# A four-block sequence kernel: the graph softmax is divided by its sums on DVE instead of on POOL

## The chip, the cores and the metric

One core of a Trainium2 chip. The metric is the device time of one execution in microseconds, the median over runs. Engines: PE is TensorE (PEld its weight loads), DVE is VectorE, ACT is ScalarE, POOL is GpSimd, SP is SyncE, which here only issues DMAs.

## The reference, cut to what matters

Sixteen items of 256 tokens by 256 features go through four blocks in turn: a low-rank block with a gelu, a graph attention, a transformer block (attention with an exact softmax, then an MLP) and a linear attention. The change touches the graph attention alone:

```python
for d in range(2):
    A = adj_f if d == 0 else jnp.swapaxes(adj_f, 1, 2)
    A = A[:, :, :NONGT, :]                       # NONGT = 20 neighbours
    aff = jnp.einsum('bnhd,bmhd->bnhm', qh, kh) * (1.0 / np.sqrt(dh))
    aff = jnp.where(mask, aff, NEG) + label_bias[:, :, None, :]
    w = jax.nn.softmax(aff, axis=-1)             # over the 20 neighbours
    out_t = jnp.einsum('bnhm,bmf->bnhf', w, kv)
```

For each item and each half of 128 tokens that softmax has 2 directions x 16 heads = 32 groups of 20 scores per token. The sums and reciprocals of the 32 groups are one number each per token.

## The kernel before

Weights stay in SBUF. The sixteen items run through a software pipeline of three stages: **F** (low-rank block, graph attention, and the queries and keys of the attention), **A** (the transformer block) and **L** (the linear attention). In one pass the program works on stage A of item i, stage L of item i-1 and stage F of item i+1. There are 18 passes with work in them: the first has F alone, the second A and F, the next 14 have all three, then one has A and L and the last L alone. (The adjacency and x of the following item are loaded by SP at the end of a pass, part N.)

Each engine has a list of steps written out by hand (`ORDER`), with the stage ahead of the colon; `K` steps are dummy matmuls that run only when F or L is alone, `M` steps compute modulation parameters in the first pass alone, and `G` is stage F under another letter. An engine works its list in order, so a step that waits holds up all behind it on that engine. Waits are on semaphores that count the named operations of each group (`dve_gat.at(s, it, "r0")` is "DVE has done r0 of the graph attention for this item"). The parts of the lists around the change:

```
PE   ... A:ot F:s1 A:yt L:lqt A:wo F:t0 A:n1 L:lc F:t1 L:ly A:n1b F:pv A:h0 A:h1 ...
DVE  ... L:lv F:r0 L:ls A:ot F:s1 M:mod A:wo F:r1 A:n1 L:lc A:n1b L:ly ...
ACT  ... F:s0 A:p3 L:lkt A:yt F:s1 L:lqt F:t0 A:n1 F:t1 A:n1b ...
POOL F:low F:parq F:parf G:r0 A:para A:xb1 L:parl A:xb2 G:r1 L:xb3
```

What these steps are, with the names that the rows show:

- `s0`, `s1` (token halves 0 and 1): PE makes the scores into FB; DVE masks them into `S` (L1231), adds the bias (L1234), takes the maximum (L1236) and subtracts it (L1238); ACT takes the exponential into `PR` (L955).
- `r0`, `r1` on DVE: sums of `PR` into `sm_f` (L1243), reciprocals into `ri_f` (L1245).
- `r0`, `r1` on POOL: `PR` times `ri_f`, in place (L548). These are the operations that move.
- `t0`, `t1`: PE transposes `PR` (L732), ACT copies the result to `big_f` (L961). `pv`: the graph values.
- `L:ls` on DVE: sums and reciprocals of the linear attention (L1374, L1376, L1378). `A:ot` on DVE: reciprocal `ri_a` (L1329) and the division of the attention's output into `big_a` (L1331), which PE transposes (`yt`) and ACT copies, and PE multiplies (`wo`); DVE then forms x3 (L1277, `x_<-SS`).
- `A:n1`, `A:n1b`: x3 is transposed on PE, DVE takes its statistics (L1262 to L1266), ACT the reciprocal root (L966, L968), DVE normalises it to `xn_a` (L1272), PE transposes it back (L588, `SS<-ident,xn_a`), ACT scales it to `xm_a`, and `h0` starts the MLP.
- POOL's others: `xb1`, `xb2`, `xb3` are additions of 128x512 (L529; `xb3` writes `lout`), `para`, `parl`, `parq`, `parf` copy a few parameters of the item, `low` copies three pieces of 128x32. `parf` of the first item waits for the modulations that DVE makes in `M:mod`.

Of the kernel before, what the change touches and what calls it, by code (L numbers as in the profile page):

```python
# [8 lines left out]
ALU = mybir.AluOpType  # L9
# [4 lines left out]
P = 128  # L14
C = D // P
TT = T // P
H = 16
# [3 lines left out]
M = 20  # L21
# [32 lines left out]
        L:lqt F:t0 A:n1 F:t1 A:n1b L:ly A:gelu A:h0 L:n3b L:tanh A:exp F:n0 A:gelu A:h1 A:h2 A:h3 F:n0b F:q F:rq F:k  # L54
    '''.split(),
    "POOL": '''
        F:low F:parq F:parf G:r0 A:para A:xb1 L:parl A:xb2 G:r1 L:xb3
    '''.split(),
    "SP": '''
        A:stack A:neg0 N:x A:neg1 L:store N:adj  # L60
# [90 lines left out]
def build(nc, x_in, cond_in, adj_in, w_in, v_in, r_in, s_in, low_in, out):  # L151
    ctx = ExitStack()
    with ctx:
        def sb(name, shape, dt=F32):
            return ctx.enter_context(nc.sbuf_tensor(name, shape, dt))

        def sem(name):
            return ctx.enter_context(nc.semaphore(name))

        def progress(name, names):  # L160
            return Progress(sem(name), names.split())
# [31 lines left out]
        zq = sb("zq", [P, C, T])  # L193
        x1 = sb("x1_", [P, C, T])
        x2 = sb("x2_", [P, C, T])
# [5 lines left out]
        sf = graph[:, 2272:2784].rearrange("p (c t) -> p c t", c=C)  # L201
        kbd = graph[:, 2784:3424].rearrange("p (g h m) -> p g h m", h=HC, m=M)
        gq1 = zq
        S = sb("S", [P, TT, 2 * H, M])
        kb = sb("kb", [P, 2 * C, M])
# [5 lines left out]
        ri_f = sb("ri_f", [P, TT, 2 * H])  # L211
        PR = sb("PR", [P, TT, 2 * H, MP])
        vbd = sb("vbd", [P, 8, 4 * DH])
# [18 lines left out]
        xb1 = sb("xb1", [P, C, T])  # L232
        xb2 = sb("xb2", [P, C, T])
# [81 lines left out]
            return sm, it * (SLOTS * n) + (s + 1 - back) * n  # L315

        pool_f = progress("pool_f", "down up0 up1 qry par")
        pool_g = progress("pool_g", "p0 p1")
        pool_a = progress("pool_a", "par xb1 xb2")
        pool_l = progress("pool_l", "par xb3")  # L320
        pe_low = progress("pe_low", "bb y1 y2 z x1")
# [2 lines left out]
        dve_adj = progress("dve_adj", "cond adjw vb mask neg bias")  # L324
        pe_gat = progress("pe_gat", "sum self q0 k q1 v s0 s1 t0 t1 pv")
        act_gat = progress("act_gat", "e0 e1 t0 t1")
        dve_gat = progress("dve_gat", "zq sf q0 kb kbd q1 vbd m0 a0 x0 d0 s0 r0 m1 a1 x1 d1 s1 r1 o0 o1 x2")
        pe_ln = [progress(f"pe_ln{i}", "in back" if i < 3 else "back") for i in range(4)]
        act_ln = [progress(f"act_ln{i}", "ln rstd xm") for i in range(4)]
        dve_ln = [progress(f"dve_ln{i}", "s0 s1 mv xn0 xn1") for i in range(4)]  # L330
# [26 lines left out]
        def each(name, stage, n):  # L357
            return {f"{name}{i}": (lambda it, s, i=i: stage(it, s, i)) for i in range(n)}
# [12 lines left out]
        def run(engine, order, stages):  # L371
            last = PAIRS - 1
            phase(order, stages, None, None, None, (0, 0))
            phase(order, stages, None, None, (0, 0), (0, 1))
            phase(order, stages, (0, 0), None, (0, 1), (1, 0))
            for it in range(last - 1):
                phase(order, stages, (it, 1), (it, 0), (it + 1, 0), (it + 1, 1))
                phase(order, stages, (it + 1, 0), (it, 1), (it + 1, 1), (it + 2, 0))
            phase(order, stages, (last - 1, 1), (last - 1, 0), (last, 0), (last, 1))
            phase(order, stages, (last, 0), (last - 1, 1), (last, 1), None)  # L380
            phase(order, stages, (last, 1), (last, 0), None, None)
            phase(order, stages, None, (last, 1), None, None)
# [80 lines left out]

        @block.gpsimd
        def _(pool):
            for p in (pool_f, pool_g, pool_a, pool_l):
                p.begin(pool)

            pool.memset(eps_c[:, :], EPS).then_inc(*const.inc("eps"))
# [73 lines left out]
                pool.wait_ge(*count(stored, it, s, 16))  # L543
                shifted(lout, x4, par_l[:, GB3 - AFF:GB3 - AFF + C]).then_inc(*pool_l.inc("xb3"))

            def gat_norm(it, s, t):
                pool.wait_ge(*dve_gat.at(s, it, f"r{t}"))
                pool.tensor_tensor(PR[:, t, :, 0:M], PR[:, t, :, 0:M],  # L548
                                   ri_f[:, t, :].unsqueeze(2).to_broadcast([P, 2 * H, M]), ALU.mult)\
                    .then_inc(*pool_g.inc(f"p{t}"))  # L550

            run(pool, ORDER["POOL"], {
                "low": low, "xb1": shift_1, "xb2": shift_2, "xb3": shift_3, **each("r", gat_norm, TT),
                "parq": par_query, "parf": par_first, "para": par_second, "parl": par_third})

        @block.tensor
        def _(pe):
# [168 lines left out]
                last.then_inc(*pe_gat.inc(f"s{t}"))  # L726

            def gat_turn(it, s, t):
                pe.wait_ge(*pool_g.at(s, it, f"p{t}"))
                pe.wait_ge(*(dve_gat.at(s, it, "m1") if t == 0 else act_gat.at(s, it, "t0")))  # L730
                for g in range(8):
                    last = pe.transpose(FB[:, g // 4, g % 4 * P:(g % 4 + 1) * P],  # L732
                                        PR[:, t, 4 * g:4 * g + 4, :].rearrange("p h m -> p (h m)"), ident[:, :])
                last.then_inc(*pe_gat.inc(f"t{t}"))
# [153 lines left out]
            def lin_out(it, s):  # L888
# [7 lines left out]
                "sum": gat_sum, "self": gat_self,  # L896
                "gq0": gat_query_0, "gk": gat_keys, "gq1": gat_query_1, "gv": gat_vals,
                **each("s", gat_scores, TT), **each("t", gat_turn, TT), "pv": gat_values,
                "n0": lambda it, s: norm_in(0, FB[:, 1, :], x2, dve_gat.at(s, it, "x2")),
                "n0b": lambda it, s: norm_back(it, s, 0, FB[:, 0, :], nf.xn),  # L900
# [169 lines left out]
        def _(dve):  # L1070
# [170 lines left out]
            def gat_sums(it, s, t):  # L1241
                dve.wait_ge(*act_gat.at(s, it, f"e{t}"))
                dve.tensor_reduce(sm_f[:, t, :], PR[:, t, :, 0:M], AX, ALU.add).then_inc(*dve_gat.inc(f"s{t}"))  # L1243
                dve.wait_ge(*dve_gat.at(s, it, f"s{t}"))
                dve.reciprocal(ri_f[:, t, :], sm_f[:, t, :]).then_inc(*dve_gat.inc(f"r{t}"))  # L1245

            def gat_out(it, s):
                dve.wait_ge(*pe_gat.at(s, it, "pv"))
                for c in range(C):
                    dve.scalar_tensor_tensor(out=zq[:, c, :], in0=FB[:, 0, c * T:(c + 1) * T],  # L1250
                                             scalar=vec("gbout")[:, c:c + 1], in1=sf[:, c, :],
                                             op0=ALU.add, op1=ALU.add).then_inc(*dve_gat.inc(f"o{c}"))
                dve.wait_ge(*dve_gat.at(s, it, "o1"))
                dve.wait_ge(*pool_a.prev(s, it, "xb1"))
                dve.scalar_tensor_tensor(out=x2[:, :, :], in0=zq[:, :, :], scalar=0.0, in1=x1[:, :, :],
                                         op0=ALU.max, op1=ALU.add).then_inc(*dve_gat.inc("x2"))
# [147 lines left out]
            def lin_out(it, s):  # L1404
# [6 lines left out]
                "gq0": lambda it, s: gat_query(it, s, 0, gq), "gk": gat_keys,  # L1411
                "gq1": lambda it, s: gat_query(it, s, 1, gq1), "gv": gat_vals,
                **each("s", gat_soft, TT), **each("r", gat_sums, TT), "pv": gat_out,
                "n0": lambda it, s: moments(it, s, 0, nf, FB[:, 1, :], pe_ln[0].at(s, it, "in")),
                "n0b": lambda it, s: normalise(it, s, 0, nf, FB[:, 1, :]),
# [81 lines left out]
```

## Time and profile before

| | |
|---|---|
| median of 3 runs | 1284.17 us (1282.99 to 1285.06) |
| profiled execution, its own time | 1290.57 us |
| its span | 1288.8 us |
| one pass with all three stages | 72.43 us |
| busy: PE, DVE, ACT, POOL | 92%, 67%, 43%, 9% |
| granted TensorE clock, mean | 0.979 of full speed |

Passes with all three stages are alike to a few hundredths of a microsecond, so one of them stands for 14; a time inside such a pass is read at the pass from about 313 us to 385 us. Busy shares are averages over the span; what a pass costs is read from the chain of waits, the work that ended last followed back to what released it.

### The profile page before, as it was taken

Reading aid. Unit: us, or ns where it says so; the run is one execution under the profiler, and the core shown is the slowest. Engines: PE = TensorE matmul, PEld = TensorE weight load, DVE = VectorE, ACT = ScalarE, POOL = GpSimd, SP = SyncE. Lnnn points to the kernel's source line nnn. Section 1 sums busy time; section 2 is a strip of 40 time slices with the busy share of each in tenths; the row PEclk is TensorE's granted clock in tenths of the full one; section 3 lists DMA queues with packets and bytes.
Section 4 is the critical chain, followed back from the end, with each engine's and each line's share of the span. In section 5 each row is a group of like instructions: output and inputs, shape, how many; then the busy total and the mean of one; then the engine's idle time right before and its main releaser. Section 6 shows DMA issues by size and latency. Waiting matters only on the chain.

```text
span 1288.8 us, 20150 instructions
## 1 busy us (share of the span) xinstructions
PE 1179.6 (92%) x8054; PEld 909.0 (71%) x8054; DVE 868.6 (67%) x1744; ACT 549.9 (43%) x916; POOL 112.7 (9%) x213
## 2 busy tenths in 40 slices
PE   5868899999999999999999999999999999998888
PEld 2655677767786777767786777767787777777576
DVE  2546578595958688595958688595958688694532
ACT  1022526345353526355353526355353526354342
POOL 1010102020010202020010202020010202010010
PEclk9978999999999999999999999999999999999898
DMA  9503030302203030302113030402114030502000
GB/s 378 213 6 87 5 83 2 96 10 69 37 31 75 1 105 2 96 10 68 38 31 75 1 105 2 96 10 67 39 31 75 1 105 2 96 2 59 24 9 9
DMA packets 49074, 72.49 MB, mean 56 GB/s; under 512 B 8259, under 2 KB 37587, under 8 KB 48083
## 3 DMA queue, kind: packets, MB, share of 16 engines
q1 hardware_dynamic: 48980, 71.21, 20.5%
q8 instruction: 63, 1.03, 0.3%
q14 instruction: 31, 0.25, 0.1%
HBM read 54.12 MB, written 16.79 MB: 55 GB/s over the span
## 4 chain that ended last, share of the span: by engine, by line
PE 62%; DVE 23%; ACT 7%; POOL 3%; issue 2%; DMA 2%; SPq 1%; DVEq 0%; POOLq 0%; ACTq 0%
PE SS L562 18%; PE FB L562 15%; PE VB L562 14%; PE LB L562 8%; DVE mx_ L1314 6%; DVE x_ L1277 2%; DMA W<-in_low 2%; POOL PR L548 2%; PE FB L732 2%; PE LB L588 1%; ACT L1054 1%; ACT probs L1010 1%; DVE xn_l L1272 1%; PE SS L588 1%; DVE S L1234 1%
## 5 line engine op out<-in xcount | busy, mean ns | idle before, releaser
L1010 ACT ACTIVATE probs<-SS 128x1024 f32<-128x1024 f32 x128 | 124.5, 1030 | 191.4 <-PE SS L562 191.4
L562 PE MATMUL SS<-stack 98*128 98x256 bf16 (+1 forms) x1024 | 149.5, 279 | 19.7 <-DVE mx_ L1314 8.2
L1314 DVE TENSOR_REDUCE mx_<-SS 128x4 f32<-128x1024 f32 x128 | 147.9, 1210 | 3.6 <-PE SS L562 3.6
L562 PEld LDWEIGHTS SS<-stack 98*128 98x128 bf16 (+1 forms) x1024 | 91.8, 99 | 67.2 <-ACT probs L1010 20.5
L562 PE MATMUL SS<-xm_a,W 128*128 128x256 f32 x512 | 117.4, 382 | 1.1 <-ACT xm_a L973 1.1
L562 PE MATMUL VB<-big_a,W 128*128 128x256 f32 x512 | 115.6, 379 | 0.0
L562 PEld LDWEIGHTS SS<-xm_a,W 128*128 128x128 f32 x512 | 94.7, 190 | 18.7 <-issue 5.8
L562 PEld LDWEIGHTS VB<-big_a,W 128*128 128x128 f32 x512 | 96.1, 190 | 12.4
L548 POOL TENSOR_TENSOR PR<-PR,ri_f 128x640 f32<-128x640 f32 x32 | 40.6, 1269 | 701.2 <-DVE ri_f L1245 700.1
L1286 DVE TENSOR_SCALAR big_f<-FB,V 128x256 f32<-128x256 f32 x64 | 27.9, 479 | 104.1 <-PE FB L562 104.1
L562 PE MATMUL FB<-graph,W 128*128 128x256 f32 (+1 forms) x512 | 90.8, 321 | 1.0 <-DVE graph L1191 1.0
L562 PEld LDWEIGHTS FB<-graph,W 128*128 128x128 f32 x512 | 77.3, 192 | 8.3 <-DVE graph L1191 1.4
L562 PE MATMUL VB<-probs,vp 128*32 128x256 f32 x1024 | 65.4, 384 | 0.5 <-ACT probs L1010 0.5
L562 PE MATMUL LB<-W,xm_l 128*128 128x256 f32 x256 | 62.5, 388 | 1.6 <-ACT xm_l L973 1.1
L562 PE MATMUL FB<-xm_f,W 128*128 128x256 f32 x256 | 58.5, 382 | 0.4 <-ACT xm_f L973 0.4
L732 PE MATMUL FB<-ident,PR 128*128 128x128 f32 x256 | 35.5, 284 | 23.7 <-POOL PR L548 23.7
L1026 ACT ACTIVATE big_a<-SS,V 128x256 f32<-128x256 f32 x128 | 50.1, 478 | 11.8 <-PE SS L562 11.6
L562 PEld LDWEIGHTS FB<-xm_f,W 128*128 128x128 f32 x256 | 49.0, 192 | 7.5 <-issue 0.9
L562 PEld LDWEIGHTS LB<-W,xm_l 128*128 128x128 f32 x256 | 48.3, 195 | 8.4 <-ACT xm_l L973 1.3
L562 PE MATMUL VB<-ident 128*128 128x256 bf16 x320 | 51.0, 284 | 0.3 <-DVE vp L1308 0.3
L955 ACT ACTIVATE PR<-S 128x640 f32<-128x640 f32 x32 | 23.6, 738 | 63.8 <-DVE S L1238 63.8
L732 PEld LDWEIGHTS FB<-ident,PR 128*128 128x128 f32 x256 | 30.0, 146 | 28.5 <-POOL PR L548 26.9
(226 smaller groups left out, 2156.3 us busy)
## 6 DMA issues: line engine op xcount, KB each, us to landing
stack<-scr SPq DMA_DIRECT2D x256, 64.0 KB, 3.1
scr<-part SPq DMA_DIRECT2D x96, 128.0 KB, 1.9
stack<-scr SPq DMA_DIRECT2D x64, 128.0 KB, 3.2
graph<-in_adj SPq DMA_DIRECT2D x16, 440.0 KB, 3.5
W<-in_low SPq DMA_DIRECT2D x2, 2048.0 KB, 19.4
x<-in_x SPq DMA_DIRECT2D x16, 256.0 KB, 2.7
W<-in_w SPq DMA_DIRECT2D x1, 4096.0 KB, 16.6
out_x<-lout SPq DMA_DIRECT2D x16, 256.0 KB, 2.1
```

Source lines behind the costliest of these rows:

```text
L548: pool.tensor_tensor(PR[:, t, :, 0:M], PR[:, t, :, 0:M], ri_f[:, t, :].unsqueeze(2).to_broadcast([P, 2 * H, M]), ALU.mult)\
L562: return pe.matmul(out_, lhsT, rhs, start=start, stop=stop)
L588: last = pe.transpose(bank[:, c * T + t * P:c * T + (t + 1) * P], src[:, t, c * P:(c + 1) * P], ident[:, :])
L732: last = pe.transpose(FB[:, g // 4, g % 4 * P:(g % 4 + 1) * P], PR[:, t, 4 * g:4 * g + 4, :].rearrange("p h m -> p (h m)"), ident[:, :])
L955: act.activation(PR[:, t, :, 0:M], S[:, t, :, :], ACT.Exp).then_inc(*act_gat.inc(f"e{t}"))
L1010: act.activation(probs[:, u % 4, :, :].rearrange("p a t -> p (a t)"), SS[:, u % 2, :], ACT.Exp)\
L1026: last = act.activation(hid[:, m, :], AB[(i + 2) % 4][:, k * T:(k + 1) * T], ACT.Gelu, bias=vec("mb1")[:, m:m + 1])
L1054: "exp": lambda it, s: act.preload_act_table_set("natural_log_exp_and_others"),
L1234: dve.tensor_tensor(scores, scores, heads(bias), ALU.add).then_inc(*dve_gat.inc(f"a{t}"))
L1277: last = dve.scalar_tensor_tensor(out=dst[:, c, :], in0=bank[:, c * T:(c + 1) * T], scalar=gate[:, c:c + 1], in1=base[:, c, :], op0=ALU.mu ...
L1286: last = dve.tensor_scalar(qk[:, k, c, :], FB[:, k, c * T:(c + 1) * T], vec(b)[:, c:c + 1], 1.0 / DH if k == 0 else 1.0, ALU.add, ALU.mult)
L1314: dve.tensor_reduce(mx2[:, :, 2 * u:2 * u + 2].rearrange("p t k -> p k t"), SS[:, u % 2, :].rearrange("p (k t n) -> p k t n", k=2, t=TT), ...
```

## The change

POOL no longer has steps `r0` and `r1`. DVE multiplies `PR` by `ri_f` itself, in both halves, right behind the reciprocal and with a wait on it; PE's `t0` and `t1` wait for DVE's `p0` and `p1` instead of POOL's. Nothing else moves: POOL's list keeps its other steps in order.

```diff
     "POOL": '''
-        F:low F:parq F:parf G:r0 A:para A:xb1 L:parl A:xb2 G:r1 L:xb3
+        F:low F:parq F:parf A:para A:xb1 L:parl A:xb2 L:xb3
     '''.split(),
...
-        pool_g = progress("pool_g", "p0 p1")
...
-        dve_gat = progress("dve_gat", "zq sf q0 kb kbd q1 vbd m0 a0 x0 d0 s0 r0 m1 a1 x1 d1 s1 r1 o0 o1 x2")
+        dve_gat = progress("dve_gat", "zq sf q0 kb kbd q1 vbd m0 a0 x0 d0 s0 r0 p0 m1 a1 x1 d1 s1 r1 p1 o0 o1 x2")
...
-            def gat_norm(it, s, t):
-                pool.wait_ge(*dve_gat.at(s, it, f"r{t}"))
-                pool.tensor_tensor(PR[:, t, :, 0:M], PR[:, t, :, 0:M],
-                                   ri_f[:, t, :].unsqueeze(2).to_broadcast([P, 2 * H, M]), ALU.mult)\
-                    .then_inc(*pool_g.inc(f"p{t}"))
...
             def gat_turn(it, s, t):
-                pe.wait_ge(*pool_g.at(s, it, f"p{t}"))
+                pe.wait_ge(*dve_gat.at(s, it, f"p{t}"))
...
                 dve.reciprocal(ri_f[:, t, :], sm_f[:, t, :]).then_inc(*dve_gat.inc(f"r{t}"))
+                dve.wait_ge(*dve_gat.at(s, it, f"r{t}"))
+                dve.tensor_tensor(PR[:, t, :, 0:M], PR[:, t, :, 0:M],
+                                  ri_f[:, t, :].unsqueeze(2).to_broadcast([P, 2 * H, M]), ALU.mult)\
+                    .then_inc(*dve_gat.inc(f"p{t}"))
```

## Rows read from the trace of the kernel before

**Rows 1.** Page, busy us (share of the span) xinstructions of each engine.

```profile
PE 1179.6 (92%) x8054; PEld 909.0 (71%) x8054; DVE 868.6 (67%) x1744; ACT 549.9 (43%) x916; POOL 112.7 (9%) x213
```

**Rows 2.** Chain of waits, one full pass: start us, us, what.

```profile
351.26 0.36 DVE ri_a L1329
...
351.65 0.70 DVE big_a L1331
...
355.85 0.89 DVE x_ L1277 x2
...
357.93 1.27 POOL PR L548
...
359.24 1.09 PE FB L732 x8
...
363.59 3.65 PE SS L562 x16
```

**Rows 3.** DVE's timeline, same pass: start us, us, instruction.

```profile
349.95 0.35 DVE L1245 RECIPROCAL ri_f<-sm_f 128x32 f32<-128x32 f32 x1
350.22 0.63 DVE L1374 TENSOR_REDUCE sm_l<-q 128x32 f32<-128x512 f32 x1
...
357.49 0.35 DVE L1245 RECIPROCAL ri_f<-sm_f 128x32 f32<-128x32 f32 x1
357.76 0.69 DVE L1262 BATCH_NORM_STATS2 stats_a<-SS 128x6 f32<-128x256 f32 x2
...
359.39 0.99 DVE L1272 TENSOR_SCALAR xn_a<-SS,mv_a,rstd_a 128x256 f32<-128x256 f32 x2
```

**Rows 4.** Timeline of POOL and PE, same pass.

```profile
356.81 1.04 POOL L529 TENSOR_TENSOR xb<-x_,par_a 128x512 f32<-128x512 f32 x1 [3.76 <-DVE x_ L1277]
...
359.14 1.04 POOL L529 TENSOR_TENSOR lout<-x_,par_l 128x512 f32<-128x512 f32 x1
...
361.06 0.60 PE L588 MATMUL SS<-ident,xn_a 128*128 128x128 f32 x4
```

**Rows 5.** Lines of POOL (page) and DVE (ns min/median/max) of the same shape.

```profile
L548 POOL TENSOR_TENSOR PR<-PR,ri_f 128x640 f32<-128x640 f32 x32 | 40.6, 1269 | 701.2 <-DVE ri_f L1245 700.1
...
L1234 DVE TENSOR_TENSOR S<-S,bias x32: 824/825/909, 58.9 to 1150.0; 128x640 f32<-128x640 f32 x32
```

**Rows 6.** Timelines of DVE and POOL, second pass and the pass without F.

```profile
136.06 1.04 POOL L529 TENSOR_TENSOR xb<-x_,par_a 128x512 f32<-128x512 f32 x1
...
136.87 0.91 DVE L1234 TENSOR_TENSOR S<-S,bias 128x640 f32<-128x640 f32 x1
...
1182.42 0.69 DVE L1300 TENSOR_TENSOR big_f<-big_f,part 128x512 f32<-128x512 f32 x1
...
1182.64 1.37 POOL L529 TENSOR_TENSOR xb<-x_,par_a 128x512 f32<-128x512 f32 x1
...
1226.62 1.04 POOL L529 TENSOR_TENSOR xb<-x_,par_a 128x512 f32<-128x512 f32 x1 [42.48 <-DVE x_ L1277]
1227.62 1.04 POOL L529 TENSOR_TENSOR lout<-x_,par_l 128x512 f32<-128x512 f32 x1
```

**Rows 7.** Timeline of all engines, first pass (F alone).

```profile
69.30 0.19 POOL L515 COPY par_f<-par_all 128x4 f32<-128x4 f32 x1 [37.64 <-DVE par_all L1142]
...
69.99 0.35 DVE L1245 RECIPROCAL ri_f<-sm_f 128x32 f32<-128x32 f32 x1
70.77 1.97 PE L732 MATMUL FB<-ident,PR 128*128 128x128 f32 x8 [9.16 <-POOL PR L548]
...
75.09 1.60 PE L732 MATMUL FB<-ident,PR 128*128 128x128 f32 x8
```

**Rows 8.** PE in the second pass, and two stretches (columns: PE, PEld, DVE, ACT, POOL busy, clock, DMA).

```profile
142.91 1.09 PE L732 MATMUL FB<-ident,PR 128*128 128x128 f32 x8 [1.80 <-POOL PR L548]
...
145.00:146.00 1.00, 0.89 (x4) 0.54 (x6) 0.00 (x0) 0.98 (x4) 0.00 (x0) 0.50 0.00 0
...
1228.00:1230.00 2.00, 1.18 (x10) 0.97 (x8) 1.86 (x8) 0.50 (x2) 0.65 (x1) 1.00 0.01 4
```

More of the change, by code:

```diff
@@ L465, in _ @@
         def _(pool):
-            for p in (pool_f, pool_g, pool_a, pool_l):
+            for p in (pool_f, pool_a, pool_l):
                 p.begin(pool)
@@ L544, in shift_3 @@
                 shifted(lout, x4, par_l[:, GB3 - AFF:GB3 - AFF + C]).then_inc(*pool_l.inc("xb3"))
-            def gat_norm(it, s, t):
-                pool.wait_ge(*dve_gat.at(s, it, f"r{t}"))
-                pool.tensor_tensor(PR[:, t, :, 0:M], PR[:, t, :, 0:M],
-                                   ri_f[:, t, :].unsqueeze(2).to_broadcast([P, 2 * H, M]), ALU.mult)\
-                    .then_inc(*pool_g.inc(f"p{t}"))
             run(pool, ORDER["POOL"], {
-                "low": low, "xb1": shift_1, "xb2": shift_2, "xb3": shift_3, **each("r", gat_norm, TT),
+                "low": low, "xb1": shift_1, "xb2": shift_2, "xb3": shift_3,
                 "parq": par_query, "parf": par_first, "para": par_second, "parl": par_third})
```

## The prediction

> **What bounds the kernel now.** I read the page first. PE is busy 92% of the span, DVE 67%, POOL 9% [rows 1], which suggests that POOL's 1.27 us multiplications are cheap and that DVE has room. The share says nothing about the place of the change, so I went to the chain of waits. In a full pass it runs on PE alone for long stretches, but around the graph softmax it hops: DVE's `ri_a` and `big_a`, PE and ACT, x3 on DVE at 355.85, then POOL's second `PR` at 357.93, then PE's `t1` at 359.24. From there PE has hardly a gap, with `h0`, `h1` at 363.59 and on to the MLP's end [rows 2]. So both places that get a new DVE instruction, in front of `big_a` and right behind x3, lie on the path; and POOL's first multiplication, which this chain does not touch, was hidden. The last view was DVE's and POOL's timelines side by side, to see what meets what.
>
> **Cost of the new instruction.** No DVE multiplication of `PR` by `ri_f` is in the trace. Its nearest relative is the bias addition: 128x640, f32, both inputs in SBUF, one of them broadcast. Its median is 825 ns, its shortest 824, its longest 909, against 1269 ns for the POOL instruction [rows 5]. I take 0.82 us; the ends are 0.82 and 0.91. It must wait for the reciprocal it reads. Such a wait costs about 0.03 us: `ri_a` starts at 351.26, lasts 0.36, and its reader starts at 351.65 [rows 2]. Two instructions that don't depend on each other overlap by 0.08: the reciprocal lasts 0.35, its follower starts 0.27 behind it [rows 3]. So an inserted multiplication starts 0.39 behind the reciprocal's start, its follower 0.74 later, and the follower is late by 0.39 + 0.74 - 0.27 = 0.86 us.
>
> **First half (p0), full pass.** Queued behind p0 on DVE are `L:ls` and `A:ot`. They run without a hole from 350.22 to `big_a` at 351.65 [rows 2, 3], so `big_a` is 0.86 late, and so are PE's `yt`, ACT's copy, `wo` and x3. Nothing there is early enough to absorb it: the chain has these steps one behind the other. POOL's p0, 1.27 us, was hidden (`t0` runs only behind `wo`), so removing it gives nothing back. Cost: +0.86.
>
> **Second half (p1), full pass.** Count from x3's start, X (355.85 before). The second reciprocal starts at X+1.64 [rows 3], so DVE's multiplication could start at X+2.03 and end at X+2.85. POOL's started at X+2.08 and ended at X+3.35, because it came behind `xb2` on POOL and was slower. So `t1` alone would gain 0.5. But queued behind p1 on DVE is `A:n1`: the statistics started at X+1.91 [rows 3] and now start at X+2.77, 0.86 late. Normalisation follows: `xn_a` ended at 360.38, X+4.53 [rows 3], now X+5.39. PE's transpose of it started at 361.06, X+5.21, behind `t1` and `ly` [rows 4]; now it waits for `xn_a` and starts at X+5.43. The gain on `t1` turns into a wait, and net +0.22. Plain sum per full pass: 0.86 + 0.22 = 1.08 us.
>
> **What POOL does when its multiplication is gone.** Before, the order `xb2`, p1, `xb3` kept `xb3` away until 359.14, X+3.29 [rows 4]. Without p1, `xb3` follows `xb2` at once: in the pass without F, where POOL has no p1, they start 1.00 apart [rows 6]. With `xb2` at X+0.96 [rows 4], `xb3` runs from X+1.96 to X+3.00, and the new DVE instruction wants to start at X+2.03, 0.07 us behind it. What happens when such two meet is in the trace. The bias addition that took 909 ns instead of 825 is the one that started at 136.87 while POOL's `xb1` ran from 136.06 to 137.10: it ended as if it had started at 136.96, 0.14 before POOL's end. The other way round, POOL's addition at 1182.64 took 1.37 instead of 1.04, with DVE's two-input instruction running from 1182.42 [rows 6]. The one that starts later stands still until nearly the end of the other. DVE's p1 would then in effect start at X+2.86 and end at X+3.68, and everything behind it is 0.82 later still: statistics, `xn_a` at X+6.21, PE at X+6.25, 1.04 behind the X+5.21 of before. `t1` starts at X+3.73, and its copy on ACT is done ahead of `pv`. Sum per full pass: 0.86 + 1.04 = 1.90 us.
>
> The Trainium skill has this as a rule ("SBUF — State Buffer", Who interferes with whom): a DVE instruction with two SBUF inputs and a GpSimd instruction that reads SBUF share an interface, and the later one fully blocks. The two collisions of this trace agree. By a reading without that rule the pass would cost 1.08, with it 1.90.
>
> Whether POOL is ahead in earnest is the open point: a lead of 0.07 us, on an engine whose spans a profile gives only roughly. Both collisions fit equal delays from start to first read on the two engines (DVE released 0.14 before POOL's end; POOL 0.14 before DVE's), and X+0.96 and X+1.64 hold in every full pass to 0.01. I take POOL as first. p0 meets nothing: `para`, `xb1` and `parl`, which stood behind POOL's p0, now run right after x4, far earlier, as in the pass without F, where `xb1` was slowed by 0.33 and nobody waited [rows 6].
>
> **First pass.** Here the change gains. POOL was held in `parf` until 69.30 for the modulations, so p0 waited although its reciprocal was long done, and PE's `t0` started at 70.77 after 9.16 us idle and `t1` at 75.09 [rows 7], both slow. Now `t0` can run early, and `t1` waits for p1: reciprocal at 69.99 + 0.86, multiplication from 71.24 to 72.06, `t1` at 72.1, 3.0 earlier. At full clock `pv` gains 3.4, at half clock about 1.3. I take -2.8.
>
> **Second pass.** No L, so no `xb3` and no collision. `ri_a` waited for PE there, so of p0's 0.86 about 0.3 is felt; p1 adds its 0.86 on `xn_a`, of which `pv`, held up by the late `t1` before, had some 0.3 to spare. My estimate is +0.85, and it hardly matters.
>
> **Sum.** 14 x 1.90 = 26.6; + 0.85 - 2.8 = +24.7 us. The profiled execution took 1290.57, so 1315.3 in its terms; it was 6.4 above the median of the runs, so 1284.2 + 24.7 = 1308.9 us. No DMA moves with the change.
>
> **Rivals.**
>
> *No collision (chance 0.28).* DVE reads first, or the meeting is harmless, and `xb3`, for which nobody waits, is the one delayed. 14 x 1.08 = 15.1; + 0.85 - 2.8 = +13.2: 1297.4 us. For it: the 0.07 us margin. Against it: both collisions on record.
>
> *Collision, and the clock falls too (0.10).* The new waits leave PE idle in pieces of 1.2, 0.3 and 0.4 us between x3 and `pv`. In the second pass, after 1.80 us idle ahead of `t1`, the granted clock stood at 0.50 at 145, the lower of its two levels [rows 8]; in the pass without F it stayed at 1.00 with PE busy 1.18 of 2.00 us [rows 8]. That pass is more like what is coming, so I expect no fall or few. At the low level eight transposes take 1.97 us instead of 1.09 [rows 7, 2], so a fall over some 3 us of PE's work costs about 1.4; if it hit half of the full passes, +10: 1319 us.
>
> *Not slower (0.06).* The delay of p0 and p1 would have to be absorbed somewhere between `big_a` and `h0`, by a slack that the chain does not show. The 14 full passes must then cost less than (2.8 - 0.85)/14 = 0.14 us each for the first pass's gain to outweigh them; with none, 1284.2 - 2.8 + 0.85 = 1282.2 us. Against it: PE waits for `big_a` and x3 in every pass.
>
> That leaves 0.56 for the forecast, whose own range is 1305 to 1312 (first pass -1.3 to -3.4, the instruction up to 0.91).
>
> **How the numbers follow.** The range takes in the plain rival and the forecast, with the clock's small effects: 1294 to 1314. About 0.2% (2.6 us) is what a measurement of this kernel tells from no change. Slower by more: 0.56 + 0.28 + 0.10 = 0.94. The last rival's 0.06 splits evenly around its 1282.2: faster 0.03, same 0.03.
>
> **What would show it.** DVE: two more instructions per item of about 0.82 us; the first-half one at 0.39 behind its reciprocal, `big_a` 0.86 later behind the first `ri_f`. The second-half one about 1.65 us long, or starting late, with `xb3` at X+1.96 beside it; if it is 0.82 long and `xb3` is the long one, the plain rival holds. Full pass 74.33 us instead of 72.43 (plain: 73.51). PE's wait ahead of `xn_a`'s transpose grows, named DVE. First pass: `t1` near 72.1. I would be wrong if DVE's own wait were cheaper than 0.86, or if a later stretch of the pass closed up.

## The result, and the profile after

The changed kernel takes 1317.36 us (median of 4 runs, 1316.58 to 1317.85), the kernel before 1284.29 us on the same chip (1282.99 to 1285.06): ratio 1.0253, 95% interval 1.0240 to 1.0266. It is 33 us slower. The forecast was 1308.9 us with a range of 1294 to 1314: right in its direction, too small by 8.5 us and outside its range. A second set of runs gave 1320.69 against 1285.88 us, ratio 1.0268 (1.0247 to 1.0288).

The page of the changed kernel, busy time of each engine, answers to [rows 1]: DVE has 34 us and 32 instructions more, POOL 21 us and 32 instructions less.

```profile
PE 1183.4 (90%) x8054; PEld 907.6 (69%) x8054; DVE 902.9 (69%) x1776; ACT 548.4 (42%) x916; POOL 91.6 (7%) x181
```

The chain of waits of one full pass of the changed kernel (start us, us, what), beside [rows 2]:

```profile
353.10 0.36 DVE ri_f L1238
...
353.48 0.82 DVE PR L1240
...
355.60 0.70 DVE big_a L1328
...
359.81 0.88 DVE x_ L1274 x2
...
361.83 1.65 DVE PR L1240
363.48 0.68 DVE stats_a L1259 x2
...
364.50 0.51 DVE lctx L1381 x2
...
365.05 1.16 PE LB L555 x8
366.20 0.60 PE SS L581 x4
```

Before, the reciprocal started at 349.95 and `big_a` at 351.65, 1.70 us later; now it is 2.50 us, with p0 between. Behind x3 (X = 359.81) the second multiplication starts at X+2.02 and lasts 1.65 us, twice what p0 takes. POOL is no longer in the chain; PE's path to the MLP runs over `lctx`, `ly` (`LB x8`) and the transpose. The chain takes up the transpose at 366.20; in PE's timeline it starts at 366.15, X+6.34, against X+5.21 in [rows 4].

POOL's timeline at the same place, changed kernel:

```profile
360.76 1.04 POOL L528 TENSOR_TENSOR xb<-x_,par_a 128x512 f32<-128x512 f32 x1 [42.72 <-DVE x_ L1274]
361.76 1.04 POOL L528 TENSOR_TENSOR lout<-x_,par_l 128x512 f32<-128x512 f32 x1
362.74 0.81 POOL L498 COPY down<-par_all 128x32 f32<-128x32 f32 x1
```

`xb3` starts at 361.76, 0.07 us ahead of p1 at 361.83, as forecast. p1 ends at 363.48; 0.82 us of work would then have begun at 362.66, 0.14 before `xb3`'s end at 362.80. The copy that follows on POOL, 0.21 us before the change, takes 0.81: now it stands still for DVE. This repeats in all 14 full passes: 14 of the 32 multiplications take 1.65 us, and POOL's lead is 0.06 or 0.07 us in each. The line of the multiplication in the changed kernel (ns min/median/max) shows both kinds:

```profile
L1240 DVE TENSOR_TENSOR PR<-PR,ri_f x32: 824/825/1653, 62.3 to 1181.8; 128x640 f32<-128x640 f32 x32
```

A pass is read best from one x3 to the next. Below, "pass" is that distance in the profiled execution. It was 72.43 or 72.44 us in 12 of the 13 between full passes before the change, and 72.47 in the last. It is 74.42 to 74.44 after it, except in two places: 75.88 and 75.67. The two have different causes. In the first, PE's clock fell. Two windows of 1 us of the changed kernel there (columns as in [rows 8]):

```profile
213.00:214.00 1.00, 0.77 (x7) 0.78 (x8) 0.97 (x5) 0.00 (x0) 0.66 (x4) 1.00 0.00 0
...
216.00:217.00 1.00, 1.00 (x7) 1.00 (x6) 0.31 (x1) 0.00 (x0) 0.00 (x0) 0.50 0.00 0
```

And PE's timeline there, x3 at 209.49:

```profile
213.23 1.09 PE L725 MATMUL FB<-ident,PR 128*128 128x128 f32 x8 [1.25 <-DVE PR L1240]
214.73 1.92 PE L555 MATMUL LB<-lctx,q3s 128*128 128x128 f32 x8 [0.41 <-DVE lctx L1381]
216.45 1.06 PE L581 MATMUL SS<-ident,xn_a 128*128 128x128 f32 x4
217.44 2.43 PE L555 MATMUL FB<-big_f,vbd 128*64 128x256 f32 x16
```

PE idles 1.25 us for p1 and 0.41 us for `lctx`, then the granted clock goes from 1.00 to 0.50 (2.4 to 1.2 GHz), and `ly` takes 1.92 instead of 1.16, the transpose 1.06 instead of 0.66. Where the clock stays up the same instructions stand at the same distances from x3, and nothing is lost.

In the second long pass, x3 at 508.66, the granted clock is 1.00 throughout. Here PE waits for transfers that land late, the longest waits being 0.78 us 49 us behind x3 and 0.78 us 60.5 us behind it:

```profile
557.67 0.61 PE L555 MATMUL SS<-stack 96*128 96x256 bf16 x4 [0.78 <-DMA stack<-scr]
569.19 1.05 PE L555 MATMUL SS<-stack 98*128 98x256 bf16 x8 [0.78 <-DMA stack<-nmx]
```

The pass without such delays reaches the last of these instructions 1.24 us sooner behind x3. So a long pass is read for both: below, a *fall* is a stretch with the clock at 0.50, a *late transfer* a wait of PE for a DMA with the clock up.

### The profile page after: what moved, and what is told of

Read it like the earlier page. It is cut to its first block, busy times and chain, and to the rows that moved or that the text cites. A ratio compares the mean times of both kernels' runs of the same rounds, so it can differ in the third digit from the quotient of the medians.

```text
span 1314.9 us, 20149 instructions
## 1 busy us (share of the span) xinstructions
PE 1183.4 (90%) x8054; PEld 907.6 (69%) x8054; DVE 902.9 (69%) x1776; ACT 548.4 (42%) x916; POOL 91.6 (7%) x181
## 4 chain that ended last, share of the span: by engine, by line
PE 58%; DVE 29%; ACT 6%; DMA 3%; issue 2%; SPq 2%; DVEq 0%; ACTq 0%
PE SS L555 17%; PE FB L555 14%; PE VB L555 13%; PE LB L555 8%; DVE mx_ L1311 7%; DVE PR L1240 3%; DVE x_ L1274 2%; DVE sm_f L1236 2%; DMA W<-in_low 2%; PE SS L581 2%; SPq L427 2%; PE LB L581 1%; ACT L1047 1%; ACT probs L1003 1%; DVE xn_l L1269 1%
## 5 line engine op out<-in xcount | busy, mean ns | idle before, releaser
L555 PE MATMUL SS<-stack 98*128 98x256 bf16 (+1 forms) x1024 | 146.7, 275 | 23.1 <-DVE mx_ L1311 8.9
L528 POOL TENSOR_TENSOR xb<-x_,par_a 128x512 f32<-128x512 f32 x32 | 38.2, 1192 | 692.0 <-DVE x_ L1274 690.7
```

The source lines that it names most:

```text
L528: return pool.tensor_tensor(dst[:, :, :], src[:, :, :], gb.unsqueeze(2).to_broadcast([P, C, T]), ALU.add)
L555: return pe.matmul(out_, lhsT, rhs, start=start, stop=stop)
```

## The experiments

Each was timed beside the kernel before, whose median in the three sets of runs was 1285.86, 1285.88 and 1285.44 us. Its single runs lie between 1281 and 1290 us, so a difference below some 2 us is read from the passes, not from the times.

**The kernel before again**

No edit. 

> The kernel before, once more, for a second profile. Theory 1 (clock): the profiled execution of before, 1290.57 us against a median near 1284.3, was an execution in which TensorE's clock stood low in more places than usual (25 to 29, 110 to 118, 145 to 148, around 1253 us of its span); then a second profile shows the same 72.43 us in the full passes, fewer or other low stretches at the ends, and a time of 1283 to 1286. Theory 2 (profiler): a profile costs this kernel some 6 us each time; then the second profiled execution is near 1290 again. Timed against before: no difference, within 0.2%.

1284.85 us (12 runs), ratio 0.9993 (0.9978 to 1.0009). The profiled execution took 1288.74 us, the slowest of the 12; its mean clock was 0.980, while the fastest, 1281.33 us, had 0.989. Over the 12 runs the time mostly follows the clock. Its passes are 72.43 or 72.44 us but for two, 72.58 and 72.62, both with late transfers. So neither theory is right as it stood: the two profiled executions of before (1290.57, 1288.74) are both at the slow end, but times of 1288.02 and 1288.61 occur beside them, and most profiled executions of the kernels below are not slow (that of the second half without the collision, 1290.31, is the fastest of its six). Where the surplus lies is seen beside the profiled execution of a kernel with the same full passes of 72.43 us (p0 early on POOL, below; 1281.64 us). The first profile of before is 4.0 us later at the second pass's x3 (139.51 against 135.47), which is in part that kernel's earlier start of `t0`. It loses 2.2 us from there to the last x3, nearly all in the two distances at the ends and not between full passes, and 2.6 us behind it. In all these places the clock of before is low in stretches. One of them, in its two profiles:

```profile
110.00:115.00 5.00, 5.00 (x28) 3.82 (x28) 3.51 (x3) 0.00 (x0) 0.00 (x0) 0.54 0.33 43
...
110.00:115.00 5.00, 5.00 (x25) 3.53 (x24) 3.97 (x4) 0.00 (x0) 0.00 (x0) 0.50 0.00 0
```

In the changed kernel's first profile the same stretch has the clock at 1.00:

```profile
110.00:115.00 5.00, 4.20 (x30) 3.28 (x29) 4.83 (x7) 0.00 (x0) 0.00 (x0) 1.00 0.00 1
```

**The collision taken away**

```diff
-        F:low F:parq F:parf A:para A:xb1 L:parl A:xb2 L:xb3
+        F:low F:parq F:parf A:para A:xb1 L:parl A:xb2 G:r1 L:xb3
...
+            def gat_apart(it, s):
+                pool.wait_ge(*dve_gat.at(s, it, "p1"))
```

> The changed kernel, with one wait more: POOL starts xb3 only when DVE has done p1, so that the two cannot meet. Theory 1 (the later of the two stands still): DVE's p1 is 0.82 us long instead of 1.65, a full pass falls from 74.42 to about 73.6 us, 14 x 0.82 = 11.5 us less than the changed kernel's 1317.4, about 1306. Rival (p1's 1.65 us has another cause, or PE's low clock makes the slowdown): p1 stays long, or the pass stays at 74.4 us, and the time stays within 3 us of 1317.

1303.09 us (1302.56 to 1304.64), ratio 1.0138 (1.0118 to 1.0159). In its DVE and POOL timeline p1 is short and `xb3` behind it:

```profile
359.97 0.82 DVE L1244 TENSOR_TENSOR PR<-PR,ri_f 128x640 f32<-128x640 f32 x1
...
360.88 1.04 POOL L528 TENSOR_TENSOR lout<-x_,par_l 128x512 f32<-128x512 f32 x1 [0.93 <-DVE PR L1244]
```

The pass is 73.60 us, 0.82 less than 74.42, and of its 13 full passes only one is longer (73.90). The longer one has late transfers, and no full pass has a fall behind x3. In time it gives 14.3 us back against the first runs of the changed kernel and 17.6 against the second, more than 14 x 0.82 = 11.5: with the collision go the falls behind x3. Shown: the collision costs 0.82 us per full pass in DVE's order of work, and something more through PE's clock.

**Only the first half on DVE**

```diff
-        F:low F:parq F:parf G:r0 A:para A:xb1 L:parl A:xb2 G:r1 L:xb3
+        F:low F:parq F:parf A:para A:xb1 L:parl A:xb2 G:r1 L:xb3
...
+                if t != 0:
+                    return
```

> Only the first half is multiplied on DVE; the second stays on POOL, where it keeps xb3 away. Theory 1 (queue): 0.86 us per full pass through big_a, a pass of 73.3 us, 14 x 0.86 = 12, a little taken back in the first pass, whose t1 no longer comes behind t0 on the same engine's late start: 1294 to 1297. Rival (p0 is hidden, all the loss is behind x3): within 3 us of before, the pass at 72.4.

1297.13 us (1295.40 to 1302.28), ratio 1.0097 (1.0075 to 1.0119). The pass is 73.24 us, +0.81, with two longer: 74.00 has a late transfer, 74.45 a fall 45 us behind x3, far from the edit. The rival, that p0 is hidden, is out. The 0.86 forecast was 0.05 too much: `ri_a` had waited about that long for PE before, as it now starts 0.02 us behind the instruction ahead of it instead of 0.10.

**Only the second half on DVE**

```diff
-        F:low F:parq F:parf G:r0 A:para A:xb1 L:parl A:xb2 G:r1 L:xb3
+        F:low F:parq F:parf G:r0 A:para A:xb1 L:parl A:xb2 L:xb3
...
+                if t != 1:
+                    return
```

> Only the second half is multiplied on DVE; the first stays on POOL. Theory 1: collision with xb3 and the later statistics, 1.04 to 1.13 us per full pass, a pass of 73.5 us: 14 x 1.1 + 0.85 = 16, about 1300. Rival (without p0's delay x3 comes earlier against POOL and the two do not meet): p1 0.82 us long, a pass of 72.7, about 1288. If the parts add, p0_only and p1_only together lose what the change lost less the gain of the first pass, 33 us.

1313.29 us (1306.45 to 1318.91), ratio 1.0218 (1.0190 to 1.0247): 13 us over the expectation, and nearly as slow as both halves together. The pass explains it. It is 73.62 us (+1.19) in five of the full passes and about 75.07 us in six, with 74.10 and 74.08 between. In these two the clock is at 1.00 and transfers are late. In the six the clock falls behind x3, and again in the 14th full pass, shown here. PE of this kernel, x3 at 1179.26:

```profile
1183.00 1.09 PE L732 MATMUL FB<-ident,PR 128*128 128x128 f32 x8 [1.25 <-DVE PR L1249]
1184.50 1.73 PE L562 MATMUL LB<-lctx,q3s 128*128 128x128 f32 x8 [0.41 <-DVE lctx L1390]
```

The granted clock behind them:

```profile
1184.00:1185.00 1.00, 0.58 (x5) 0.50 (x5) 0.90 (x3) 0.97 (x3) 0.00 (x0) 0.95 0.00 0
1185.00:1186.00 1.00, 1.00 (x6) 1.00 (x6) 0.55 (x2) 0.43 (x1) 0.00 (x0) 0.50 0.00 0
```

The waits are the same 1.25 and 0.41 us as in the changed kernel, and such a fall costs 1.45 us of pass, every time. The undisturbed passes of the two edits add up to the change's (0.81 + 1.19 = 2.00); that their times don't (11.3 + 27.4 = 38.7 against 33.1 and 34.8) goes with how many passes are hit, 7 of 14 here.

**The second half on DVE, without the collision**

p1_only, with POOL's `xb3` behind p1 as in the kernel without collision.

> Only the second half on DVE, and POOL's xb3 waits for it. Theory 1: p1 0.82 us long, a full pass of 73.62 - 0.82 = 72.80 us; with PE waiting less between x3 and the MLP the falls of the clock of p1_only (passes of 75.07) go too: 14 x 0.37 = 5 us above before, 1290 to 1292. Rival (the clock falls come from DVE's p1 as such, not from the length of PE's waits): passes up to 74.2 us stay, 1300 or more.

1292.87 us (1290.31 to 1297.88), ratio 1.0055 (1.0034 to 1.0077). The pass is 72.80 us, +0.37; of the 13 two are longer (72.99, 73.38), both by late transfers. The 0.82 us per pass went, and the falls behind x3 with them: 20 us between two kernels that differ only in when a POOL instruction starts that nobody waits for. Of these, 14 x 0.82 = 11.5 are the collision and 7 x 1.45 = 10 the falls of the one profile. PE now waits 0.43 us for p1 instead of 1.25. So the falls go with the long wait, and not with p1 on DVE as such. Over all profiles, the clock fell behind x3 in 11 of the 42 full passes with the waits of 1.25 and 0.41 us (two profiles of the changed kernel, one of p1 alone), and there in no full pass of any other profile.

**p0 behind big_a**

```diff
-        F:s0 L:lv F:r0 L:ls A:ot F:s1 M:mod A:wo F:r1 A:n1
+        F:s0 L:lv F:r0 L:ls A:ot F:p0 F:s1 M:mod A:wo F:r1 A:n1
```

> p0_only, with DVE's multiplication moved behind big_a, so that PE gets big_a at its old time. Theory (DVE has no hole between the first scores and x3; what stands in front of S's chain delays x3 through DVE itself): x3 still comes 0.7 to 0.8 us late, a full pass of 73.1 to 73.25 us, no better than p0_only. Rival (the cost of p0 is only that it stands ahead of big_a): a full pass of 72.5, 1286.

1293.69 us (1291.96 to 1298.77), ratio 1.0068 (1.0046 to 1.0090); pass 72.99 us, +0.56, but for 73.74 with a late transfer. DVE's timeline of this kernel:

```profile
349.65 0.69 DVE L1338 TENSOR_TENSOR big_a<-SS,ri_a 128x512 f32<-128x512 f32 x1
350.26 0.82 DVE L1250 TENSOR_TENSOR PR<-PR,ri_f 128x640 f32<-128x640 f32 x1
350.99 0.82 DVE L1231 TENSOR_TENSOR S<-FB,mask 128x640 f32<-128x640 f32 x1
...
353.56 0.82 DVE L1238 TENSOR_TENSOR S<-S,mx_f 128x640 f32<-128x640 f32 x1
354.30 0.87 DVE L1284 SCALAR_TENSOR_TENSOR x_<-SS,par_a,xb 128x256 f32<-128x256 f32 x2
```

DVE has no hole from `big_a` to x3, which starts 4.65 us behind `big_a` instead of 4.20. Now the path to x3 is DVE's own list instead of PE. The theory's size (0.7 to 0.8) was too large and the rival's (0.1) too small: 0.25 of p0's 0.81 us was its place, the other 0.56 is work for which DVE has no hole.

**The changed kernel again**

> The changed kernel once more, for more executions and a second profile. Theory (PE's clock falls in some full passes, how many differs from execution to execution): full passes of 74.42 us with a few between 74.6 and 75.9, a time of 1315 to 1320, a spread over executions of some us that goes with the mean granted clock. Rival (the two long passes of the first profile are a fixed property of the program, the 3rd and the 7th): the same two passes are long again.

1320.69 us (1317.10 to 1322.08), ratio 1.0268 (1.0247 to 1.0288), mean clocks 0.977 to 0.982. Passes of 74.43 us, but 74.98, 74.60, 75.88 and 75.89. The first two have late transfers, the other two falls, and a third fall is in the 14th full pass. None of the three is where the first profile has its fall, so the falls are not tied to an item.

**PE's waits filled**

```diff
+            def fill(n):
+                def step(it, s):
+                    for _ in range(n):
+                        mm(SS[:, 1, 0:2 * P], bits[:, 0:P], bits)
```

> The changed kernel, with dummy matmuls (results not used) in PE's three waits of a full pass: 6 ahead of yt, 8 ahead of t1, 2 ahead of ly, each short enough to end within the wait. Theory (PE's idle pieces between big_a and the MLP let the granted clock fall in some passes): the passes of 74.6 to 75.9 go, all are 74.42, the time falls by 4 to 8 us against the changed kernel and spreads less: 1311 to 1316. Rival (the falls have nothing to do with these waits): long passes stay, 1317 to 1321.

1312.96 us (1310.72 to 1315.87), ratio 1.0220 (1.0198 to 1.0242), against 1.0253 and 1.0268 without the dummies, in other sets of runs. The time fell as the theory said. Its profile still has two long passes, 75.66 and 75.18, where the theory expected none, but neither has a fall at the filled waits. In 75.18 a transfer is late, with the clock at 1.00. In 75.66, x3 at 280.32, the clock falls 47 us behind x3:

```profile
328.00:329.00 1.00, 1.00 (x7) 0.72 (x5) 0.65 (x1) 0.00 (x0) 0.00 (x0) 0.50 0.00 0
```

So the falls behind x3 are absent with PE's longest wait there cut to 0.38 us by dummies of 0.11 us each, as without the collision. It is one profile, and the two of the changed kernel had only 1 and 3 such falls in 14 passes, so this run supports the theory and does not prove it; how the chip decides stays open.

**POOL kept and eased (best, best_filled, p0_first, p1_halves)**

```diff
-        F:low F:parq F:parf G:r0 A:para A:xb1 L:parl A:xb2 G:r1 L:xb3
+        F:low F:parq G:r0 F:parf A:para A:xb1 L:parl G:r1 A:xb2 L:xb3
...
+                for name, lo, hi in ((("p0", 0, 2 * H),), (("p1a", 0, H), ("p1b", H, 2 * H)))[t]:
+                    pool.tensor_tensor(PR[:, t, lo:hi, 0:M], PR[:, t, lo:hi, 0:M],
...
                 for g in range(8):
+                    if t == 1 and g == 4:
+                        pe.wait_ge(*pool_g.at(s, it, "p1b"))
```

This is the kernel before, with POOL's p0 ahead of `parf`, p1 ahead of `xb2`, and p1 in two halves of 16 heads. 

> The kernel before, with POOL kept and eased: p0 ahead of parf (takes POOL's wait for the modulations out of the first pass), p1 ahead of xb2, and p1 in two halves of 16 heads so that PE's transposes start on the first. Theory: t1 ends 0.3 to 0.5 us earlier per full pass and the pass falls from 72.43 to 71.9 to 72.1 us, the first pass gives 2 to 3 us: 1275 to 1280 against 1285. Rival (behind t1 the pass is bound by ly or xn_a just as much): the passes stay at 72.4 and only the first pass gains, about 1282.

1279.76 us (1276.65 to 1280.57) against 1285.88: ratio 0.9949 (0.9931 to 0.9967). It beats both kernels, though by little. The pass is 72.15 us, 0.28 less, where 71.9 to 72.1 was expected. Its one longer pass, 72.98, has late transfers and not a fall.

> The kernel before, with POOL's p1 in two halves of 16 heads. Theory: t1 starts on the first half, the pass falls from 72.43 to about 72.2, 14 x 0.25 = 3.5 us; together with p0_first it explains best. Rival (all of best's 0.28 us per pass comes from p1 ahead of xb2): 72.4.

The halves alone, 1281.38 us (12 runs), ratio 0.9967 (0.9956 to 0.9979), pass 72.15 as well: all of the gain per pass is theirs, and p1 ahead of `xb2` adds nothing. Its POOL and PE:

```profile
426.40 1.41 POOL L549 TENSOR_TENSOR PR<-PR,ri_f 128x320 f32<-128x320 f32 x2
427.18 1.34 PE L735 MATMUL FB<-ident,PR 128*128 128x128 f32 x8 [0.37 <-POOL PR L549]
```

Two halves take 1.41 us instead of 1.27, but PE starts on the first 0.78 us after POOL has.

> The kernel before, with one step moved: POOL does p0 ahead of parf, so that t0 of the first pass no longer waits for the modulations. It asks for the first pass's share by itself. Theory (2.8 us as predicted): 1282 to 1283.5 against 1285.9, the full passes 72.43 as before. Rival (p0 and t0 early, but p1 on POOL comes behind DVE's reciprocal at 69.99 anyway and PE's clock is low there): less than 1 us.

1283.86 us (12 runs) against 1285.44, ratio 0.9996 (0.9983 to 1.0009): no difference that the runs resolve. `t0` starts at 64.85 instead of 70.77 and `t1` at 72.23 instead of 75.09, but `pv` at 76.23, against 77.94 and 77.08 in the two profiles of before: 0.8 to 1.7 us, the rest eaten by dummy matmuls at the low clock. Its interval leaves room for a gain of at most 2.2 us, so the 2.8 of the theory is out.

> The kernel best, with 1, 4 and 1 dummy matmuls at the same three places. Theory: best had one long pass (72.98) in its profile, so at most 1 us is to be had, 1278 to 1280. Rival: the dummies delay yt or ly by their own length, passes of 72.3, 1281 to 1283.

1280.45 us (12 runs), ratio 0.9966 (0.9951 to 0.9980), pass 72.26: the dummies cost 0.11 us per pass and bring nothing. The rival was right about the pass.

## Why the prediction was wrong, point by point

The passes add up. Per pass against 72.43 us, from passes with neither a fall nor a late transfer:

| kernel | p0 on DVE | p1 on DVE | collision | pass, undisturbed | over before |
|---|---|---|---|---|---|
| p0 alone | yes | | | 73.24 | 0.81 |
| p1 alone, apart | | yes | | 72.80 | 0.37 |
| p1 alone | | yes | yes | 73.62 | 1.19 |
| both, apart | yes | yes | | 73.60 | 1.17 |
| the change | yes | yes | yes | 74.42 | 1.99 |

0.81 + 0.37 = 1.18 and 1.18 + 0.82 = 2.00.

- **p0, 0.86.** Right in mechanism; it measured 0.81.
- **p1 through the statistics, 0.22.** It measured 0.37. The forecast took `xn_a` as what PE's transpose would wait for. In fact `lctx` is as late, PE waits for it ahead of `ly`, and the transpose starts 1.10 us behind `ly`'s start instead of 0.89: with the collision at X+6.34, not X+6.25. It also takes 0.66 us instead of 0.60.
- **The collision with xb3, 0.82.** Right to the hundredth: 1.65 us, `xb3` 0.07 us ahead, p1 in effect started 0.14 before its end. The Trainium skill ("SBUF — State Buffer", Who interferes with whom) says that of two such instructions the one that issues first has the shared ports and the other fully blocks. This trace agrees, in both directions, since POOL's `down` copy then takes 0.60 us longer beside p1.
- **1.90 per full pass** was 1.99, 1.2 us too little over 13 distances. The second pass, +0.85, was +1.3 (the distance from its x3 to the next, 71.5 before and 72.8 in the second profile of the changed kernel). But the distance into the pass without F grew by only 0.5. Together the passes were forecast at 14 x 1.90 + 0.85 = 27.5 us and measured, without falls and late transfers beyond before's, 27.7: this is not where the forecast missed.
- **First pass, -2.8.** `t1` did come early: 22.95 us behind the transpose of the modulations at 47.98, against 25.87 before (49.22 to 75.09). But `pv`, counted from the same place, gained 0.4 to 1.9 us between the two profiles of each kernel, and the single edit that gives this gain alone could not be told from nothing (at most 2.2 us). This term of the sum is the second step that failed: 2.8 us were taken off that the times don't show.
- **Clock.** This is the larger of the two steps that failed. The forecast took "no fall or few" and priced it at nothing. In the two profiles of the changed kernel the falls beyond before's cost 2.8 and 4.2 us between the second pass's x3 and that of the pass without F: 1.45 in one full pass and 1.37 in the first distance; 2 x 1.45 in two full passes and 1.27 in the last distance. The rival with the chance 0.10, at 1319 us, had the mechanism and the price (1.4 us a fall), but took half of the passes; it was 1 and 3 of 14.
- **Late transfers.** The sum has no term for them. They cost 1.2 and 0.7 us in the same two profiles, nothing and 0.3 in the two of before. Whether the change makes them later isn't shown.
- **From the profile to the median.** The forecast added its 24.7 us to the median of before, so the 6.4 us by which before's profiled execution was slow are not in the miss. But that surplus is not owed by another kernel: the changed kernel's profiled execution, 1316.58, is its fastest of four. That the forecast's 1315.3 "in its terms" is so near is chance.

The stretch between the two x3 (second pass to the last with A and L) shows the sum without the ends. It went from 1086.2 and 1086.4 us to 1117.9 and 1118.8: +32. Of that, 13 x 1.99 = 25.9 are the passes; the first distance (71.5 to 72.8, each with one fall in it) adds 1.3 and the last (73.0 to 73.5, each with low clock in parts of it) 0.5; falls beyond before's and late transfers are the other 4.1 and 4.9. With the clock alike, the last two could be somewhat different: the kernel with p0 early on POOL, whose full passes are before's, has 70.2 and 72.0. The medians differ by 33.1 and 34.8. Against the 24.7 forecast: 2.8 to 4.2 from the falls, 0.4 to 1.2 from late transfers, 0.2 from the passes and the 2.8 of the first pass make about 32. The rest, 1 to 3 us, is not traced; no profile shows an execution of before at its median.

Open: how many passes an execution loses to the clock can't be told from a kernel's text. Behind x3 it was 1 and 3 of the 14 full passes in the two profiles, 7 of 14 with p1 alone, none where the collision was taken away. How much the low clock at the start and the end differs between the kernels wasn't separated either.

## What to carry to other kernels

An instruction moved from an idle engine to one at 67% costs up to its full length if the stretch around it has no hole (0.81 of 0.82 us for p0, 0.37 for p1 without the collision); the timeline of that stretch says so, the page doesn't. Ask what the removed instruction kept apart: here POOL's multiplication was the spacer that kept an addition nobody waits for from meeting DVE's two-input work, and without it the multiplication doubled, and PE's waits grew so that the clock fell in some passes. Compare stretches whose clock is up in both profiles, and give the clock falls a term of their own when a change lengthens PE's waits. When a single pass is long, look at its clock and at its waits for DMA before naming a cause.

## What the runs showed of the hardware that was not expected

- A lead of 0.07 us is enough for POOL to hold DVE's two-input instruction for 0.83 us, in each of the 14 full passes. With `xb3` made to wait, none of the 32 multiplications was held.
- The granted clock fell in full passes behind waits of PE of which the longest was 1.25 us. The same waits at the same distances from x3 left it at 1.00 in other passes of the same execution; a fall there cost 1.45 us of pass.
- Late transfers alone, with the clock at 1.00, made single passes up to 1.24 us longer.
- Runs of one unchanged kernel spread from 1281 to 1290 us, with mean granted clocks from 0.991 to 0.980.
